# Second reading of the ternary weights: five tiles of eight on ScalarE, three on VectorE by two comparisons, none on GpSimd

### Which function is being tuned?

```python
def weight_quant(w):
    scale = 1.0 / jnp.clip(jnp.mean(jnp.abs(w)), EPS, None)
    return jnp.clip(jnp.round(w * scale), -1, 1) / scale
x = x + attn_a(_layernorm(x), ...)            # x: (8, 2048, 1024)
x = x + ffn(_layernorm(x), w1, b1, w2, b2)    # w1: (4096, 1024), w2: (1024, 4096)
x = x + attn_b(_layernorm(x), ...)
x = x + ffn(_layernorm(x), w1, b1, w2, b2)
```

### What was edited?

The clip on GpSimd is gone. Halves 1, 3, 4, 6 and 7 of eight are now ScalarE's, in its two passes as before. Halves 0, 2 and 5 are not touched by ScalarE: VectorE waits for their load itself, compares the raw weights with minus half the mean into a small fp8 buffer, then with half the mean and subtracts the first result. The spots in the two programs stay where they were. New waits keep one engine from writing into `w8` where the other's staged half still lies.

```diff
     def on_scalar(i):
-        return i % 8 in (1, 4, 6)
+        return i % 8 not in (0, 2, 5)
+    def under(i, scalar):
+        before = [j for j in range(i) if half_slot(j)[1] == i // 4 and on_scalar(j) == scalar]
+        return before[-1] if before else -1
...
-        def clip(i):
-            e.wait_ge(S["a_wq"], 33 + i)
-            e.tensor_scalar(out=half_buf(i), in0=half_buf(i), scalar1=C32 - 1.0, scalar2=C32 + 1.0, op0=Alu.max,
-                            op1=Alu.min).then_inc(S["g_clip"], 1)
...
             for i in (first - 2, first - 1):
                 if i >= 0 and on_scalar(i):
-                    e.wait_ge(S["a_wq"], 33 + i)
+                    e.wait_ge(S["a_wq"], 32 + half_done(i)[1])
                     if i >= 32:
                         e.wait_ge(S["a_q8"], half_done(i)[1] - 1)
+                    if under(i, False) >= 0:
+                        e.wait_ge(S["v_q8"], half_done(under(i, False))[1])
                     e.activation(W8[:, 1024 * i:1024 * i + 1024], half_buf(i), Act.Sign, bias=cst[:, 6:7],
                                  scale=1.0, saturate=False).then_inc(S["a_q8"], 1)
             for i in (first, first + 1):
                 if i > 63:
                     break
-                if i % 32 == 0:
+                if not on_scalar(i):
+                    continue
+                if i % 32 in (0, 1):
                     e.wait_ge(S["v_wscale"], i // 32 + 1)
...
         def ternary(gg, spot):
             for i in (16 * gg - 68 + 2 * spot, 16 * gg - 67 + 2 * spot):
                 if 0 <= i < 64 and not on_scalar(i):
-                    e.wait_ge(S["g_clip"], half_done(i)[1])
-                    e.tensor_scalar(out=W8[:, 1024 * i:1024 * i + 1024], in0=half_buf(i), scalar1=-C32,
-                                    scalar2=None, op0=Alu.add, saturate=False).then_inc(S["v_q8"], 1)
+                    e.wait_ge(S[half_slot(i)[0]], half_count(i))
+                    if half_done(i)[1] > 1:
+                        e.wait_ge(S["v_q8"], half_done(i)[1] - 1)
+                    step(e.tensor_scalar(out=g["low"][:], in0=half_buf(i), scalar1=fc[:, 46 + i // 32:47 + i // 32],
+                                         scalar2=None, op0=Alu.is_lt, saturate=False))
+                    after()
+                    if under(i, True) >= 0:
+                        e.wait_ge(S["a_q8"], half_done(under(i, True))[1])
+                    e.scalar_tensor_tensor(out=W8[:, 1024 * i:1024 * i + 1024], in0=half_buf(i),
+                                           scalar=fc[:, 44 + i // 32:45 + i // 32], in1=g["low"][:], op0=Alu.is_gt,
+                                           op1=Alu.subtract, saturate=False).then_inc(S["v_q8"], 1)
```

More of the change, by code:

```diff
@@ L88 @@
          ("mixc", [128, 24], F32), ("dec", [128, 24], F32), ("decr", [16, 4], F32), ("ax", [128, 40], F32),
-         ("wacc", [128, 32], F32), ("onesw", [128, 128], F32), ("stage", [128, 2048], F32)]
+         ("wacc", [128, 32], F32), ("onesw", [128, 128], F32), ("low", [128, 1024], FP8), ("stage", [128, 2048], F32)]
 SB_AB = [("xln", [128, 2 * C], BF16), ("xnT", [128, 2048], BF16), ("qT", [128, 2048], BF16),
@@ L115 @@
         "d_wk", "d_wv", "d_wr", "d_wo", "d_bw",
-        "v_cst", "a_wq", "v_wsum", "p_wsum", "v_wscale", "g_clip", "v_q8", "a_q8", "a_lw", "a_dec",
+        "v_cst", "a_wq", "v_wsum", "p_wsum", "v_wscale", "v_q8", "a_q8", "a_lw", "a_dec",
         "v_avar", "g_astd", "v_aln", "a_aln", "p_axt", "a_axt", "v_xc", "v_dif", "a_pk", "a_pv", "a_pr",
@@ L416, in attn_a_gpsimd @@
                 root(2 * gg + 3)
-            for i in range(16 * gg - 64, 16 * gg - 48):
-                if i >= 0 and not on_scalar(i):
-                    clip(i)
     def attn_b_gpsimd(e):
@@ L1199, in wscale @@
             after()
+            step(e.tensor_scalar(out=fc[:, 44 + w:45 + w], in0=fc[:, 40 + w:41 + w], scalar1=0.5, scalar2=None,
+                                 op0=Alu.mult))
+            step(e.tensor_scalar(out=fc[:, 46 + w:47 + w], in0=fc[:, 40 + w:41 + w], scalar1=-0.5, scalar2=None,
+                                 op0=Alu.mult))
+            after()
             e.reciprocal(out=fc[:, 36 + w:37 + w], in_=fc[:, 40 + w:41 + w]).then_inc(S["v_wscale"], 1)
@@ L1368, in attn_a_vector @@
         residual(15)
-        e.wait_ge(S["v_q8"], half_done(63)[1])
+        e.wait_ge(S["v_q8"], 24)
+        e.wait_ge(S["a_q8"], 40)
         e.wait_ge(S["v_res"], 32)
```

### What does the profiler show before the change?

How to read it: one execution, slowest core, us unless ns; L and a number is a source line. 1 busy time by engine, 2 the same in 40 slices (tenths; PEclk the granted TensorE clock), 3 DMA queues, 4 the chain that set the end, 5 groups by cost and what they waited for, 6 DMA issues and landing times.

```text
span 1940.5 us, 31407 instructions; the slowest of 8 cores (1920.8 to 1940.5 us)
## 1 busy us (share of the span) xinstructions
PE 1629.7 (84%) x11044; PEld 936.5 (48%) x11044; DVE 1143.6 (59%) x2107; ACT 1017.4 (52%) x1368; POOL 371.2 (19%) x262
## 2 busy tenths in 40 slices
PE   2498846566369999999998888888988999999998
PEld 2365524344134444444545666566643454444544
DVE  3377557566456667666653554555566666667663
ACT  3487737556244545545545655555544545545543
POOL 1000046557421112112100111111011112112110
PEclk9699967778679999999998998999998999999999
DMA  9988435535590110101103011111130110110100
GB/s 175 257 255 257 131 104 187 190 86 182 183 178 23 44 44 23 44 33 34 44 25 98 23 67 56 56 65 66 71 138 2 43 44 23 44 44 23 44 12 33
DMA packets 59145, 167.53 MB, mean 86 GB/s; under 512 B 5984, under 2 KB 6240, under 8 KB 58992
## 3 DMA queue, kind: packets, MB, share of 16 engines
q1 hardware_dynamic: 50384, 148.22, 22.9%
q0 software_dynamic: 8608, 17.30, 5.5%
HBM read 149.25 MB, written 33.55 MB: 94 GB/s over the span
## 4 chain that ended last, share of the span: by engine, by line
PE 65%; DMA 12%; DVE 9%; issue 6%; ACT 4%; SPq 2%; POOL 2%; DVEq 0%; ACTq 0%; POOLq 0%
PE pb L645 23%; PE pb L632 22%; DMA r_hbm<-xt 3%; PE pb L700 3%; DMA w<-w_t 3%; DMA warena<-wv_t 2%; PE pbf L741 2%; DMA xt<-r_hbm 1%; PE pb L621 1%; PE pbf L759 1%; PE pbf L621 1%; PE pb L741 1%; PE pb L759 1%; PE pb L499 1%; PE pb L725 1%
## 5 line engine op out<-in xcount | busy, mean ns | idle before, releaser
L632 PE MATMUL pb<-w,xqT 128*128 128x512 fp8e4 x2048 | 471.5, 382 | 5.3 <-ACT xqT L1019 3.1
L645 PE MATMUL pb<-w,hqT 128*128 128x512 fp8e4 x2048 | 452.0, 379 | 0.0
L645 PEld LDWEIGHTS pb<-w,hqT 128*128 128x128 bf16 x2048 | 199.0, 98 | 234.4
L632 PEld LDWEIGHTS pb<-w,xqT 128*128 128x128 bf16 x2048 | 196.2, 98 | 221.5 <-issue 11.2
L1034 ACT ACTIVATE hbuf<-hbuf 128x1024 f32<-128x1024 f32 x128 | 134.7, 1052 | 121.7 <-DVE hbuf L1427 117.3
L1028 ACT ACTIVATE hqT<-pb,cst 128x1024 bf16<-128x1024 f16 x64 | 71.3, 1114 | 176.1 <-PE pb L621 176.1
L1427 DVE SCALAR_TENSOR_TENSOR hbuf<-pb,fx,b1r 128x512 f32<-128x512 f32 x128 | 94.4, 747 | 80.1 <-PE pb L632 77.6
L1039 ACT ACTIVATE sqjunk<-hbuf 128x1024 bf16<-128x1024 f32 x128 | 135.0, 1055 | 9.3 <-ACT hbuf L1034 0.4
L1427 DVE SCALAR_TENSOR_TENSOR hbuf<-pb,warena 128x512 f32<-128x512 f32 x128 | 94.4, 748 | 72.0 <-PE pb L632 69.5
L700 PE MATMUL pb<-xnT,warena 128*128 128x256 bf16 x1024 | 129.0, 289 | 3.6 <-ACT kT L1092 3.1
L499 PE MATMUL pb<-xv,warena 128*128 128x256 bf16 x512 | 72.9, 304 | 56.2 <-ACT th L960 56.2
(11 more groups left out here) (239 smaller groups left out, 2567.4 us busy)
## 6 DMA issues: line engine op xcount, KB each, us to landing
w<-w_t SPq DMA_DIRECT2D x32, 1024.0 KB, 15.6
xt<-r_hbm SPq DMA_DIRECT2D x57, 512.0 KB, 4.0
w<-w_t SPq DMA_DIRECT2D x42, 512.0 KB, 6.0
r_hbm<-xt SPq DMA_DIRECT2D x37, 512.0 KB, 2.6
y<-xt SPq DMA_DIRECT2D x16, 512.0 KB, 2.9
stage<-w_t SPq DMA_DIRECT2D x14, 512.0 KB, 5.4
xt<-x SPq DMA_DIRECT2D x12, 512.0 KB, 5.0
warena<-w_t SPq DMA_DIRECT2D x8, 512.0 KB, 5.5
```

What stands on the lines that cost most here:

```text
L632: m = e.matmul(pb[cb % 4][:], xqT[:, 128 * ic:128 * ic + 128], W8[:, 4096 * cb + 512 * ic:4096 * cb + 512 * ic + 512], start=(ic == 0), st ...
L645: m = e.matmul(pb[4 + oh][:], hqT[:, 128 * hc:128 * hc + 128], W8[:, o:o + 512], start=(hc == 0), stop=(hc == 31))
```

### How fast was the old version?

| | |
|---|---|
| median of 3 runs | 1933.54 us (1930.55 to 1937.24) |
| profiled execution, its own time | 1941.51 us |
| its span, slowest core | 1940.5 us |
| PE, DVE, ACT, POOL busy | 1629.7, 1143.6, 1017.4, 371.2 us |
| 375 to 400 us: PE, DVE, ACT, POOL busy of 25 | 18.6, 21.1, 22.1, 18.4 us |
| 400 to 425 us | 14.7, 14.2, 9.8, 17.4 us |
| 250 to 275, 350 to 375, 425 to 450 us: granted clock | 0.57, 0.64, 0.65 |

### What happened to the run time?

The edit saved 0.68% of the run time.

The changed kernel takes 1919.99 us (median of 4 runs, 1917.76 to 1923.30) against 1932.80 us before; the ratio is 0.9932 with a 95% interval of 0.9909 to 0.9956. That is 12.8 us less, 0.7%. The forecast was 1903 us, 30 us less.

A forecast was written before the change was run, and what follows sets the result against it. It took a loop of latencies, with no engine full, to bound the second reading. 8 us at the end plus 28 us earlier in the loop, less 6 us of VectorE's work, gave 30 us off: 1903 us, range 1882 to 1925 us.

The forecast's parts named there:

- a loop of latencies bounds this stage: Second reading of the weights: no engine is full; SyncE waits 163.4 us for VectorE, ScalarE 53.2 us for loaded halves.
- the clip at the end of the stage was in the chain: End of the second reading: GpSimd's clips hold 12 us, less 4 us for VectorE's last comparisons, 8 us gained.
- the clip's latency, ScalarE's 8 fewer passes and a third of its wait for loads bring 28 us: Earlier in the loop: clip latency, shorter ScalarE waits (a third of 53.2 us) and fewer passes (10 us), about 28 us.
- a way the prediction named but did not price: Ending GpSimd's traffic should give back elsewhere part of VectorE's 9 us of added work; no separate size given.
- VectorE's work costs 6 us net: Second reading: 48 comparison pairs at 2.0 us replace 40 passes at 975 ns, 9 us more, 6 us on the path.
- The forecast's rival: VectorE's longer pairs delay slots and gates, 9 us and drains land on the path; about 1942 us, slower given 0.06.

### Why was the prediction right in direction and twice too large?

The kernel got 12.8 us faster, from 1932.80 to 1919.99 us, because the clip on GpSimd left the second reading of the weights. This is shown by a run of the kernel before in which the clip covered 8 of 1024 columns and all else stayed: it took 0.9899 of the time, 19.5 us less. The other half of the change, the new split with two comparisons on VectorE, took some 6 us back, by a difference of ratios that is itself uncertain by about 6 us. (Every difference between two runs below has about that uncertainty, unless it is a duration in a trace.)

- **That a loop of latencies bounds this stage, not a full engine: right.** ScalarE waits 65 us in it for loaded halves, and SyncE waits 138 us for VectorE to free a slot. With VectorE's halves one spot earlier in its program, and no work less, the changed kernel fell by another 15 us (ratio 0.9852 to the kernel before, against 0.9932), and ScalarE's wait from 65.1 to 37.8 us (mean of 8 cores).
- **That the clip at the end of the stage was in the chain: right, with sizes somewhat too large.** The forecast put 12 us on the clips there and took 4 off for VectorE's last comparisons, 8 us in all. From the last group's denominators to the feed-forward block's first matmul the mean over the cores was 78.5 us before, 71.3 us with the clip cut short alone, and 72.8 us in the changed kernel: 7.2 us less 1.5, 5.7 in all.
- **That the clip's latency, ScalarE's 8 fewer passes and a third of its wait for loads bring 28 us: this term failed.** Its 28 us were a third of 53.2 us and 10 us of passes, so the clip's own latency ahead of the end had no price in it. The prediction said itself that slots would still be freed late at VectorE's unmoved spots, and then counted on shorter waits all the same. ScalarE's wait for loads fell by 6.4 us with the clip cut short alone and by nothing in the changed kernel (65.8 us before, 65.1 us after, mean of 8 cores). Of the saved passes nothing is seen either: with 16 passes (18 us) added to the changed kernel, the ratio stayed at 0.9929, and 10.7 us of them came out of ScalarE's waits for loads. That passes taken away are worth as little as passes added is inferred from this, not shown. In place of 28 us the clip brought 19.5 - 7.2 = 12 us ahead of the tail.
- **Part of that may have come by a way the prediction named but did not price: GpSimd and VectorE hinder each other.** VectorE's last pass took 671 to 1557 ns with the clip running and never more than 696 ns with it cut short; the scans took 811 ns before and 738 ns after. In all VectorE's busy time fell by 20 us when the clip was cut short. With clips on GpSimd whose results nobody used, the changed kernel went up to a ratio of 0.9976, so 8.5 us came back, roughly, as the intervals touch. The Trainium skill ("SBUF — State Buffer", section "SBUF: two separate sides") says that the two engines share a pair of ports, in some kinds of VectorE's operations, as "an exclusive lock, not a bandwidth split", which one of them holds for its whole instruction. The trace agrees in part. Single passes more than double in length while most are untouched, but none grew by more than 0.9 us, and a clip lasts 3.62 us or more, so no pass was seen to wait for a whole clip.
- **That VectorE's work costs 6 us net: the number was met, by luck.** The pair was forecast at 2.0 us and measured 745 + 1285 = 2030 ns. But it was set against 975 ns, the mean of passes beside the clip. By itself the pass takes 685 ns, so VectorE's added work once the clip is gone is 24 x 2.03 - 40 x 0.685 = 21 us, not 9. Such work does reach the end: with the second pass left out (31 us of VectorE) the changed kernel took 1903.71 and 1905.66 us, 15 us less. At that half, 21 us would cost some 10 us (an estimate), and 6 us was measured, the two within the uncertainty. Seen from the kernel before, the clips' 20 us and the comparisons' 21 us of VectorE cancel: its busy time went from 1143.6 to 1146.1 us.

The forecast's rival, that VectorE's pairs delay the slots so much that the loop gives nothing and the time rises to 1942 us, did not come about, but it names the real counterweight. What is not settled is how the clip's 12 us ahead of the tail divide between VectorE running undisturbed and the shorter way of a half to its slot's release. For the first speak the 20 us that VectorE no longer loses; for the second, the 11.7 us of clips ahead of the tail in the chain of the slowest core before. The run with unused clips does not divide them: these lengthened VectorE's instructions by 7.4 us only, and GpSimd's square roots stood behind them, for which VectorE waited 3 us more.

### What carries over to other kernels?

When buffers are freed at fixed places in an in-order program, ask first where those places stand: moving them one step brought 15 us with the same work, where an engine that waits for those buffers could be given 18 us more of work at no cost that shows. Price an engine's work by its undisturbed duration when the change also takes away what disturbs it, and read that from the smallest and median durations, not the mean. Saved passes on an engine that then waits for a load are best counted as zero until a run shows otherwise. And idle work that is put on an engine to measure its disturbance still delays what stands behind it in that engine's program; look for those waits before reading the result.

### What did the runs show of the hardware?

- VectorE's float32 to fp8 pass over 128x1024 takes 685 ns undisturbed and up to 1557 ns beside GpSimd's in-place clip of the same shape, which takes 3.62 us at the least and 3743 ns in the mean.
- The second comparison, which reads a float32 half and an fp8 mask, is 1285 ns long and stayed at 1283 to 1286 ns on the slowest core of every run that had it, also beside the spare clips, while the one-source comparison rose to as much as 900 ns and the scans to 985 ns:

```profile
L1234 DVE SCALAR_TENSOR_TENSOR w<-w,fcol,low x17: 1283/1285/1286, 269.0 to 461.1; 128x1024 fp8e4<-128x1024 f32 x17
```

```profile
L1309 DVE TENSOR_TENSOR_SCAN sa<-dec,sa,pn x34: 720/752/985, 225.2 to 489.4; 128x256 f32<-128x256 f32 x34
```

  Beside the second comparison it is the clip that gets longer. On this core all 23 spare clips with no VectorE instruction beside them took 1.06 us; one that starts while the comparison runs takes up to 1.98 us, and the nearer to the comparison's start, the longer:

```profile
314.12 1.28 DVE L1234 SCALAR_TENSOR_TENSOR w<-w,fcol,low 128x1024 fp8e4<-128x1024 f32 x1
...
314.58 1.75 POOL L429 TENSOR_SCALAR spare<-warena 128x256 f32<-128x256 f32 x1 [4.13 <-ACT w L938]
...
316.48 1.06 POOL L429 TENSOR_SCALAR spare<-warena 128x256 f32<-128x256 f32 x1 [0.15 <-POOL spare L429]
```

  Here 0.82 us of the comparison were left when the clip began, and the clip grew by 0.69 us. By the same section of the Trainium skill ("SBUF — State Buffer") a VectorE operation with two inputs in SBUF also contends with a GpSimd operation that reads SBUF, as the spare clips do, and the one that starts first blocks the other. For the scan and for clips that start behind this comparison the trace agrees; a comparison that starts while a clip runs shows no longer duration on this core (on one other core a single one reached 1433 ns), and there the measurement decides.
- A clip of 128x256 float32 took 1.06 us on GpSimd alone and one of 128x1024 took 3.62 us, so four small ones keep it busy for 4.2 us where one large one does for 3.6. In the mean, with VectorE beside them, it was 5.1 against 3.7 us.
